# Twelve one-hot table pieces of later tiles go ten to tile 1 and two to tile 2, in place of four to each of tiles 1 to 3

### What does this kernel compute?

```python
e = jnp.stack([tbl_f[ids[:, f]] for 39 fields], axis=1)   # (512, 39, 16)
x = e
outs = []
for W in (W0, W1):                                         # 128 outputs each
    inter = (x[:, :, None, :] * e[:, None, :, :]).reshape(B, last * F, D)
    x = jnp.einsum('bid,hi->bhd', inter, W)
    outs.append(x.sum(axis=-1))
z = jnp.concatenate(outs, axis=-1)
h = jnp.concatenate([z, dense_ctx], axis=1)
h = jnp.maximum(h @ W_top1 + b_top1, 0.0)
h = jnp.maximum(h @ W_top2 + b_top2, 0.0)
y = h @ W_top3
```

### What was edited?

`LATER = [0, 10, 2, 0]` is the number of fields that tiles 1, 2 and 3 find by one-hot, twelve in all as before. The indirect lookups become 21, 29, 37 and 39 for the four tiles, 126 in all, in the same order. The key spreading goes from four matmuls of 384 columns to twelve of 128; the comparison is one call of 8 blocks and one of 4; the picks and sums become one pick of 8 fields with one sum and one pick of 4 with two sums. The waits of ScalarE follow.

```diff
--- before.py
+++ after.py
@@ -35,7 +35,7 @@
 ORDER = FIELDS_A + FIELDS_B + [f for f in range(F) if SIZES[f] > ROWS_B]
 NA, NB = len(FIELDS_A), len(FIELDS_B)
 SMALL = NA + NB
-LATE = 4
+LATER = [0, NA, 2, 0]
 B_ROW = 32
 KEY_ROWS = B_ROW + NB
 WA, WB = SPAN_A * D, SPAN_B * D
@@ -127,7 +127,7 @@
 def looked_up_fields(tile, p):
 
     first, end = part(p)
-    return range(max(first, SMALL if tile == 0 else LATE), end)
+    return range(max(first, SMALL if tile == 0 else LATER[tile]), end)
 
 
 def build(nc, ids, keys, tables_a, tables_b, marks, dense3, sel, ident, ones_col, w0a, w0b, w1, wt1, wt1d3, wt2, wt3, b1, b2, tables, out):
@@ -190,14 +190,12 @@
         masks = gram_flat[:, NA * WA + NB * WB + 1024:]
         mask_a = masks[:, 0:NA * SPAN_A].rearrange("p (f a) -> p f a", a=SPAN_A)
         mask_b = masks[:, 128:128 + NB * SPAN_B].rearrange("p (f a) -> p f a", a=SPAN_B)
-        mask_l = masks[:, 256:256 + (TILES - 1) * LATE * SPAN_A].rearrange("p (t f a) -> p t f a", f=LATE, a=SPAN_A)
+        mask_l = masks[:, 256:256 + sum(LATER) * SPAN_A].rearrange("p (f a) -> p f a", a=SPAN_A)
         x1T_lo_flat = x1T_lo[0:KEYS_A, :, :, :].rearrange("p c n h -> p (c n h)")
         prod_lo_flat = prod_lo[:, :, :, :].rearrange("p s a n -> p (s a n)")
         hot_a = x1T_lo_flat[:, 0:NA * P]
         hot_b = prod_lo_flat[0:KEYS_B, 0:NB * P]
-        end_a, end_b = NA * P, NB * P
-        hot_l = [x1T_lo_flat[:, end_a:end_a + 2 * (B - P)].rearrange("k (f b) -> k f b", f=2),
-                 prod_lo_flat[0:KEYS_A, end_b:end_b + 2 * (B - P)].rearrange("k (f b) -> k f b", f=2)]
+        hot_l = prod_lo_flat[0:KEYS_A, NB * P:(NB + sum(LATER)) * P]
 
         w0a_sb = prod[:, 0, :, :].rearrange("p a n -> p (a n)")[:, 0:(CHUNKS + 1) * H]
         w0b_sb = prod[:, 1, :, :].rearrange("p a n -> p (a n)")[:, 0:(CHUNKS + 1) * H]
@@ -602,20 +600,22 @@
 
 
                 pe.wait_ge(picked_done, 4)
-                for f in range(LATE):
-                    mm = spread(f, KEYS_A, P, B - P, sel_ps[f // 2][:, f % 2, :])
-                    if f % 2 == 1:
+                later = [(t, f) for t in range(TILES) for f in range(LATER[t])]
+                for k, (t, f) in enumerate(later):
+                    mm = spread(f, KEYS_A, t * P, P, sel_ps[k // 8][:, k // 4 % 2, k % 4 * P:(k % 4 + 1) * P])
+                    if k in (7, len(later) - 1):
                         mm.then_inc(spread_done, 1)
-                pe.wait_ge(hot_done, 5)
-                for t in range(1, TILES):
-                    o = [gz_ps[0], gz_ps[1], t_ps][t - 1]
-                    for f in range(LATE):
-                        mm = find_a(hot_l[f // 2][:, f % 2, (t - 1) * P:t * P], f, o[:, f * WA:(f + 1) * WA])
-                    mm.then_inc(found_done, 1)
+                for k, (t, f) in enumerate(later):
+                    if k % 8 == 0:
+                        pe.wait_ge(hot_done, 4 + k // 8)
+                    o = [gz_ps[0], gz_ps[1], t_ps][k // 4]
+                    mm = find_a(hot_l[:, k * P:(k + 1) * P], f, o[:, k % 4 * WA:(k % 4 + 1) * WA])
+                    if k in (7, len(later) - 1):
+                        mm.then_inc(found_done, 1)
 
             small_first()
             small_later()
-            pe.wait_ge(picked_done, 4 + TILES - 1)
+            pe.wait_ge(picked_done, 4 + 2)
             pe.wait_ge(consts_in, 6 * 16)
             do_tile(0)
             pe.wait_ge(w1_in, 16)
@@ -660,7 +660,7 @@
                 for p in range(PARTS):
                     first, end = part(p)
                     if p == 0:
-                        act.wait_ge(small_done, 4 + tile)
+                        act.wait_ge(small_done, 4 + [0, 2, 3, 3][tile])
                     if looked_up_fields(tile, p):
                         act.wait_ge(looked_up[tile][p], 16 * len(looked_up_fields(tile, p)))
                     copy(emb_split[:, first:end, :].bitcast(F32R),
@@ -966,8 +966,8 @@
                 dve.wait_ge(keys_ready, 3)
                 mask(mask_a[:, :, :], place_a[:, 0, :], NA, SPAN_A)
                 mask(mask_b[:, :, :], place_b[:, :], NB, SPAN_B)
-                for t in range(1, TILES):
-                    m = mask(mask_l[:, t - 1, :, :], place_a[:, t, 0:LATE], LATE, SPAN_A)
+                mask(mask_l[:, 0:LATER[1], :], place_a[:, 1, 0:LATER[1]], LATER[1], SPAN_A)
+                m = mask(mask_l[:, LATER[1]:, :], place_a[:, 2, 0:LATER[2]], LATER[2], SPAN_A)
                 m.then_inc(keys_ready, 1)
 
             def hot_first():
@@ -998,18 +998,27 @@
                     gather(fields(NA + 4 * i, 4), 4, SPAN_B, 3 + i)
 
             def hot_later():
-                for i in range(2):
-                    dve.wait_ge(spread_done, 3 + i)
-                    equal(hot_l[i], sel_ps[i][0:KEYS_A, :, 0:B - P],
-                          marks_sb[0:KEYS_A, 0:1]).then_inc(hot_done, 1)
+                dve.wait_ge(spread_done, 3)
+                equal(hot_l[:, 0:8 * P], sel_ps[0][0:KEYS_A, :, :].rearrange("k a n -> k (a n)"),
+                      marks_sb[0:KEYS_A, 0:1]).then_inc(hot_done, 1)
+                dve.wait_ge(spread_done, 4)
+                equal(hot_l[:, 8 * P:], sel_ps[1][0:KEYS_A, 0, :], marks_sb[0:KEYS_A, 0:1]).then_inc(hot_done, 1)
 
             def pick_later():
-                for t in range(1, TILES):
-                    dve.wait_ge(found_done, 4 + t)
-                    dve.wait_ge(small_done, 3 + t)
-                    found = [gz_ps[0], gz_ps[1], t_ps[:, :]][t - 1]
-                    pick(found, mask_l[:, t - 1, :, :], LATE, SPAN_A)
-                    gather(emb[:, t, 0:LATE * D].rearrange("p (f d) -> p f d", d=D), LATE, SPAN_A, 4 + t)
+                def fields(t, f, n):
+                    return emb[:, t, f * D:(f + n) * D].rearrange("p (f d) -> p f d", d=D)
+
+                dve.wait_ge(found_done, 5)
+                dve.wait_ge(small_done, 4)
+                pick(gz_pair[:, :, :].rearrange("p a n -> p (a n)"), mask_l[:, 0:8, :], 8, SPAN_A)
+                gather(fields(1, 0, 8), 8, SPAN_A, 5)
+                dve.wait_ge(found_done, 6)
+                dve.wait_ge(small_done, 5)
+                pick(t_ps[:, :], mask_l[:, 8:, :], 4, SPAN_A)
+                dve.wait_ge(picked_done, 6)
+                for t, f, k in ((1, 8, 0), (2, 0, 2)):
+                    keep = picked[:, k * WA:(k + 2) * WA].rearrange("p (f d a) -> p f d a", f=2, d=D)
+                    nc.vector.tensor_reduce(fields(t, f, 2), keep, mybir.AxisListType.X, ALU.add).then_inc(small_done, 1)
 
             keys()
             places()
```

### What did one profiled run look like?

One profiled execution on the slowest core, in us unless ns is written; L12 is line 12 of the kernel. 1 busy time (PEld: TensorE's weight loads), 2 busy tenths in 40 slices (PEclk: granted clock), 3 DMA queues, 4 the chain that ended last, 5 costly groups with the idle time before them and its releaser, 6 DMA issues.

```text
span 267.6 us, 3691 instructions
## 1 busy us (share of the span) xinstructions
PE 228.8 (85%) x1306; PEld 196.1 (73%) x1306; DVE 181.8 (68%) x225; ACT 165.8 (62%) x260; POOL 137.2 (51%) x130
## 2 busy tenths in 40 slices
PE   1873457977948999999899999998999999879996
PEld 1853444755736788998777889876788998669994
DVE  3499958689824989767769985776988659552200
ACT  6922034564638889426998963389898157799122
POOL 4778778787777887787778778750000000000000
PEclk9996756899995999999999999999999999999999
DMA  6996000021121001111220021212001010210000
GB/s 185 272 369 210 6 10 7 5 30 19 21 31 23 12 5 21 18 18 19 28 35 9 8 29 11 27 15 32 8 0 23 4 25 0 33 19 0 2 0 0
DMA packets 25713, 10.63 MB, mean 40 GB/s; under 512 B 21880, under 2 KB 24536, under 8 KB 25487
## 3 DMA queue, kind: packets, MB, share of 16 engines
q1 hardware_dynamic: 21663, 9.36, 14.4%
q0 software_dynamic: 4032, 1.04, 4.3%
HBM read 7.82 MB, written 0.00 MB: 29 GB/s over the span
## 4 chain that ended last, share of the span: by engine, by line
POOL 51%; PE 23%; issue 15%; ACT 7%; DMA 2%; DVE 1%; POOLq 0%; ACTq 0%
POOL emb L350 51%; PE gz_ps L478 7%; ACT gram_sb L657 3%; PE x_ps L446 2%; PE x_ps L447 2%; PE x_ps L448 2%; PE sel_ps L427 1%; ACT prod_hi L657 1%; PE gz_ps L468 1%; ACT embT L657 1%; PE gz_ps L470 1%; PE gz_ps L469 1%; DMA emb<-tbl_dram,ids_sb 1%; DMA ids_sb<-ids_dram 1%; PE sel_ps L641 1%
## 5 line engine op out<-in xcount | busy, mean ns | idle before, releaser
L350 POOL DMA_INDIRECT emb<-tbl_dram,ids_sb x126 | 137.0, 1088 | 40.9 <-issue 38.1
L827 DVE TENSOR_TENSOR prod_lo<-prod,prod_hi 128x1024 fp32r<-128x1024 f32 x48 | 58.6, 1221 | 24.0 <-ACT prod_hi L657 23.6
L657 ACT ACTIVATE prod_hi<-prod 128x1024 fp32r<-128x1024 f32 x64 | 60.4, 946 | 17.4 <-DVE prod L853 16.6
L853 DVE TENSOR_TENSOR prod<-sel_ps,base_sb 128x1024 f32<-128x1024 f32 x48 | 58.4, 1219 | 9.8 <-PE sel_ps L427 7.6
L446 PE MATMUL x_ps<-prod_hi,w_hi 128*128 128x512 f32 x96 | 40.2, 419 | 5.0 <-DVE prod_lo L827 3.4
L657 ACT ACTIVATE gram_sb<-gz_ps 128x320 f32<-128x320 f32 x64 | 42.5, 772 | 2.6 <-PE gz_ps L470 2.6
L478 PEld LDWEIGHTS gz_ps<-gram_sb,w_sb 128*128 128x128 f32 x312 | 37.1, 192 | 2.7 <-ACT gram_sb L657 1.7
L447 PE MATMUL x_ps<-prod_lo,w_hi 128*128 128x512 f32 x96 | 38.8, 404 | 0.0
L448 PE MATMUL x_ps<-prod_hi,w_lo 128*128 128x512 f32 x96 | 38.3, 399 | 0.0
L478 PE MATMUL gz_ps<-gram_sb,w_sb 128*128 128x128 f32 x312 | 37.7, 276 | 0.5 <-ACT gram_sb L657 0.5
L427 PE MATMUL sel_ps<-embT,sel_r 78*128 78x512 f32 x96 | 33.2, 430 | 2.2 <-ACT embT L657 1.1
(11 more groups left out here) (120 smaller groups left out, 313.8 us busy)
## 6 DMA issues: line engine op xcount, KB each, us to landing
w_sb<-w_dram SPq DMA_DIRECT2D x1, 2496.0 KB, 15.9
e_diag<-e_rows SPq DMA_DIRECT2D x128, 19.5 KB
emb<-tbl_dram,ids_sb POOLq DMA_INDIRECT x126, 2.4
wt_sb<-wt_dram SPq DMA_DIRECT2D x2, 512.0 KB, 16.7
gram_sb<-tables_a_dram SPq DMA_DIRECT2D x1, 640.0 KB, 4.7
gram_sb<-tables_b_dram SPq DMA_DIRECT2D x1, 640.0 KB, 7.1
prod<-w0a_dram SPq DMA_DIRECT2D x1, 448.0 KB
prod<-w0b_dram SPq DMA_DIRECT2D x1, 448.0 KB
```

The source lines that it names most:

```text
L350: pool.indirect_dma_start(emb[:, tile, f * D:(f + 1) * D], None, tables[f], bass.IndirectOffsetOnAxis(ap=ids_sb[:, tile * F + f:tile * F + ...
L657: return nc.scalar.activation(o, i, ACT.Copy)
L827: return nc.vector.tensor_tensor(o, whole, hi, ALU.subtract)
L853: nc.vector.tensor_tensor(prod[:, s, :, :], sel_ps[s % 2][:, :, :], base, ALU.mult).then_inc(mult_done, 1)
```

### How long did it take before?

| what | value |
|---|---|
| median of three runs | 268.06 us |
| the profiled execution's own time | 269.44 us |
| its span in the profile | 267.6 us |
| PE busy | 228.8 us (85%) |
| DVE busy | 181.8 us (68%) |
| ACT busy | 165.8 us (62%) |
| POOL busy | 137.2 us (51%) |
| chain that ended last | POOL 51%, PE 23%, issue 15%, ACT 7% |
| granted TensorE clock, mean | 0.949 of full speed |

### What was predicted before the run?

It took GpSimd's 126 lookups to bound the kernel up to tile 3's start and TensorE's work on tile 3 the rest; 268.06 + 1.07 us for the gap's price gave 269.1, predicted as 269.0 us, range 267.2 to 270.5.

### Faster or slower?

Slower: a run takes 0.58% more time than it did.

The changed kernel took 270.12 us (median of 20 runs, 268.48 to 270.95), the kernel before 268.31 us (20 runs). The ratio is 1.0058, with a 95% interval of 1.0039 to 1.0076, so it is slower by 1.0 to 2.0 us. The prediction was 269.0 us, with "within 0.5%" as the likeliest case.

What follows compares the result with a forecast made beforehand.

Steps and rivals of the forecast that it cites:

- The number of lookups bounds the start of tile 3: At tile 3's start: GpSimd's row stays at 126 lookups, so tile 3 can't start before 179.7 us.
- The wait at tile 1 goes, tile 2 has none to speak of: ScalarE's 4.64 us wait at tile 1 goes; tile 2 is wanted at 125.0 us, its rows come at 125.2.
- The gap at tile 3 grows to about 5.5 us: Idle time before tile 3: wanted at 174.2 us, rows at 179.7, so about 5.5 us against 0.28 before.
- The gap's price is 1.07 us: Last split to base rows, at low clock: 7.39 us at tile 1 against 6.32 at tile 3, now unhidden there.
- the slower way: Strongest way to the slower side: low clock held longer, or lookups ending a microsecond later, giving 270.3 us.

### Why was the prediction right, and where its steps missed?

**The main cause.** The change moves idle time from the start of tile 1 to the start of tile 3. What it gains early is given back there, as the number of lookups ahead of tile 3 is the same, and TensorE then restarts at a low clock at a place where nothing hides it. This costs 0.4 to 1.1 of the 1.56 us that the ratio of 1.0058 stands for; what makes the rest was not settled. The time from tile 3's last split to its base rows was 6.32 us in the kernel before and 6.68, 7.24 and 7.41 us in three executions of the changed one. With matmuls put into the gap it was 6.31 us, and the kernel took 1.0022 times the time before (0.9996 to 1.0048), where the changed kernel took 1.0052 times (1.0023 to 1.0080) on the same chip. The way within the trace shows the cause; the two intervals overlap.

**"The number of lookups bounds the start of tile 3": right.** GpSimd issues 126 lookups in both kernels, and tile 3's rows came at 179.70 us before and at 178.42 to 179.63 us after. With four lookups of tile 3 replaced by plain loads, the changed kernel took 0.9864 times the time before, 4.8 us less than unedited. The kernel before with the same edit took 0.9996 times (0.9972 to 1.0019): there the engines are held up at tile 1, by 3.28 us in its trace. In the trace of the kernel before ScalarE was done with the first two parts of tile 3's split at 179.42 us and the rows came at 179.70. So in the kernel before both limits, lookups and engines, met at tile 3 within 0.3 us, and relieving the engines alone could bring nothing.

**"The wait at tile 1 goes, tile 2 has none to speak of": right.** It was 4.64 us at tile 1, and no wait stands at tiles 1 and 2 after.

**"The gap at tile 3 grows to about 5.5 us": mis-sized.** It was 2.89, 4.14 and 4.03 us in three executions. The step took ScalarE to be ready for tile 1 at 76.07 us, as in the one trace of before. With the new code it began to split tile 1's rows at 76.25 to 77.67 us in six executions, against 75.39 and 75.67 in two of the old code: tile 0 itself ran 0.6 to 2.3 us longer, with a granted clock of 0.63 to 0.70 between 34 and 60 us against 0.68 and 0.77. The later start comes out of the gap, and so need not cost anything at the end. The clocks overlap, and what lowers them early on was not tried. In two of the three executions the gap was shorter also because the rows came before 179.70 us, at 178.42 and 178.64.

**"The gap's price is 1.07 us": right in kind, and near in size.** It measured 0.36, 0.92 and 1.09 us above the 6.32 us of before. The granted clock in the eight microseconds around tile 3's start was 0.79, 0.60 and 0.69, between the two levels of 1.2 and 2.4 GHz as the half-speed stretch covers part of the window, and 1.00 before. The price isn't in proportion to the wait: over all traces, at tile 1 or 3, the way took 6.30 to 6.32 us behind waits of 0.28 to 2.05 us, 6.68 and 6.46 us behind 2.89 and 3.28 us, and 7.24 to 7.41 us behind 4.03 to 4.64 us, unless the gap was filled. This price was the only slowdown in the predicted 269.0 us. The Trainium skill, "TensorE: Matmul & The Clock Gate", section "Why this matters for your kernels", advises against idle gaps between bursts of matmuls, since the clock drops behind them; the trace agrees, with eight transposes in 1.93 us behind a gap of 4.46 us and in 1.10 us behind one of 0.34 us.

**What is left.** The medians rose by 1.8 us and the ratio stands for 1.56 us (1.0 to 2.0), while the clock's price is 0.4 to 1.1 us. The kernel with the filled gap (1.0022) and the one with four fields for each of tiles 1 to 3 in the new code (1.0018) both stand about 0.5 us above the kernel before, with intervals that hold 1. Lookups that end later would explain that, and the times lean that way. An execution takes 1.8 us more than its span, and 81.6 us from the base rows to the end. By that the rows of tile 3 come at about 178.6 us in an execution at the median of before (268.31 us, with 6.32 us to the base rows), and at 179.3 to 180.0 us in one at the median of the changed kernel (270.12 us, with 6.68 to 7.41 us). This is an estimate, as the one trace of the kernel before is of an execution 1.1 us above its median. The 20 executions of the changed kernel also fall into two groups: 8 up to 269.31 us, seven of them with a mean granted clock of 0.936, and 12 from 270.07 us, nine of them with 0.943. The slower group shows no lower clock, so more time at the low clock is not what parts the two. Why the lookups would end later in the new code was not tried; a small cost of the new early part itself isn't excluded either.

**The chances.** "Within 0.5%" was held likeliest, at 0.60, and "slower by over 0.5%", at 0.33, came. The time of 270.12 us lies inside the range of 267.2 to 270.5 us, near its upper end. It is closest to the slower way that the prediction named: a longer low clock or lookups that end a microsecond later, 270.3 us.

### What carries over to other kernels?

When one serial resource (here the queue of lookups) feeds all tiles, handing work round between the tiles changes when they start and not when the last one can; count what the last tile still needs before crediting a wait that vanishes early. If the engines and the feed meet at the last tile, it takes both fewer lookups and engines that are ready sooner: here the two edits at once gave 3.6 us, while four lookups fewer alone gave a ratio of 0.9996 and the change alone cost 1.56 us. And an idle gap carries a restart price for TensorE, which is hidden in an early tile and bare in the last.

### What did the runs show of the hardware beyond that?

In these traces the time of an indirect lookup goes with what VectorE does when it starts. GpSimd and VectorE in the changed kernel's timeline:

```profile
159.03 1.73 POOL L348 DMA_INDIRECT emb<-tbl_dram,ids_sb  x1 [0.30 <-issue]
161.07 0.94 POOL L348 DMA_INDIRECT emb<-tbl_dram,ids_sb  x1 [0.30 <-issue]
162.32 0.94 POOL L348 DMA_INDIRECT emb<-tbl_dram,ids_sb  x1 [0.30 <-issue]
163.57 1.81 POOL L348 DMA_INDIRECT emb<-tbl_dram,ids_sb  x1 [0.30 <-issue]
```

```profile
158.72 1.22 DVE L827 TENSOR_TENSOR prod_lo<-prod,prod_hi 128x1024 fp32r<-128x1024 f32 x1
161.53 1.23 DVE L853 TENSOR_TENSOR prod<-sel_ps,base_sb 128x1024 f32<-128x1024 f32 x1 [1.59 <-PE sel_ps L425]
...
163.34 1.23 DVE L827 TENSOR_TENSOR prod_lo<-prod,prod_hi 128x1024 fp32r<-128x1024 f32 x1 [0.58 <-ACT prod_hi L657]
```

Here a lookup that starts within a subtraction of two SBUF operands (L827) ends about 0.8 us behind the subtraction's end (159.94 to 160.76, and 164.57 to 165.38); those that overlap only the product from PSUM (L853), at 161.07 and 162.32, take 0.94 us. From 62 us on 30 lookups of this trace start within such a subtraction, and 28 of them end 0.8 to 0.9 us behind it. The Trainium skill, "SBUF — State Buffer", section "SBUF: two separate sides", calls the port pair that VectorE and GpSimd share an exclusive lock, held for the whole instruction, and counts a VectorE operation with two SBUF inputs in, against a GpSimd operation that reads SBUF; these rows fit that, as the lookup reads its indices from SBUF. The end of the 126 lookups then hangs on how the two engines' operations fall together. That may be what moves tile 3's start: the lookups were busy for 135.7 and 135.8 us in the executions whose rows came at 178.42 and 178.64 us, and for 137.1 us in the one with 179.63.
